# A recommendation tower: softmax weights transposed in plain block order, a shorter warm-up, and the wraps of the first block on ScalarE

## The chip, the cores and the metric

The kernel runs on one core of a Trainium2 chip. The metric is the device time of one launch in microseconds. The kernel before was timed three times: 1255.68, 1256.19 and 1256.33 us, so its median is 1256.19 us.

## The reference

1024 batch rows each have 33 embedding vectors of 128 floats, gathered from 33 tables. Every pair of fields is multiplied element by element (528 pairs), passed through a 128x128 linear layer with relu, scored against a per-row vector, and the softmax over the 528 scores weights the pair products. A small tower follows.

```python
e = jnp.stack([tbl_0[ids[:, 0]], ..., tbl_32[ids[:, 32]]], axis=1)
row, col = np.triu_indices(33, k=1)
inner = x[:, row] * x[:, col]
fm = jax.nn.relu(jnp.einsum('bpd,ad->bpa', inner, attn_W) + attn_b)
scores = jnp.einsum('ba,bpa->bp', gnn_feature, fm)
attn = jax.nn.softmax(scores, axis=1)
attn_output = jnp.einsum('bp,bpd->bd', attn, inner) * 100.0
z = jnp.concatenate([gnn_feature, attn_output], axis=1)
h = jnp.concatenate([z, r_gnn_feature], axis=1)
h = jnp.maximum(h @ W_top1 + b_top1, 0.0)
h = jnp.maximum(h @ W_top2 + b_top2, 0.0)
y = h @ W_top3
```

## The kernel before

The program is written engine by engine, and each engine runs its own list in the order of the code; semaphores tie the lists together. The batch is cut into 256 sets of 4 rows (names with `s` or `e`), 64 blocks of 4 sets (`n`, `m`), and 8 softmax tiles of 32 sets (`T`). A pair of sets `e` and `e+1` is one step of the main loop; every second step carries a "side" job for the next block.

- **TensorE** does for a set two groups of matmuls, A and B, each into three banks of PSUM (L602 in one piece, L592 to L594 as products of high and low parts). Two such groups of banks exist, so a group can only start when ScalarE's relu has emptied the one of two groups earlier. It also does the scores of a set (L638), the transposes of the next block's gathered rows (L669), and the weighted sums of an older block (L655).
- **VectorE** makes the pair products (`product`, L338), the low parts (L345), the products and sums of the weighted block (L352, L357) and the softmax steps: the maximum (L370), the scaling into `normed` (L391) and `softmax_turn`, the transposition in 32x32 blocks (L396).
- **ScalarE** does the relus (L468), the high parts (L476), the copies of the next block's fields with their wrap (L487, L488, L492), the exponentials (L523), and the fill copies into `diag` (`fill_diag`, L505).
- **GpSimd** issues the gathers: one indirect DMA for each set (L242) and one for each tile's last field (L256).

`diag` is a block-diagonal operand: partitions 32g to 32g+31 hold group g's weights. The fill copies of a tile stand behind the high part of a step and ahead of the relu of B. `diag_pieces` puts two copies of 8 sets in each of the steps with `e` modulo 32 equal to 4 and 6, and one copy of 24 sets in each of the steps 8, 10, 12 and 14. Steps 4, 8 and 12 carry side work, steps 6, 10 and 14 do not. For the last tile ScalarE fills two groups after the tower's fourth job, and VectorE fills the other two (L447).

At the start TensorE runs `WARM_UP` matmuls on the identity (L677) and only then transposes the first gathered rows: the last field (L661) and the four sets of block 0 (L682). ScalarE copies these to `last_t` and `fields` (L498, L458). VectorE then completes block 0 set by set with `wrap_first` (L309 puts in the last field, L312 repeats the first 16 fields) and forms the products. The matmuls of B of set 0 (L619) wait for all four sets' copies and wraps.

Of the kernel before, what the change touches and what calls it, by code (L numbers as in the profile page):

```python
# [4 lines left out]
BATCH, FIELDS, DIM, GNN = 1024, 33, 128, 128  # L5
# [5 lines left out]
def dlrm_tower_kernel(nc, gnn_t, ids_cols, table_base, table, w_top1, b_top1, w_top2, b_top2, w_top3, attn_w_t,  # L11
# [11 lines left out]
    P = 128  # L23
    GROUPS = 4
# [19 lines left out]
    WHOLE = 2  # L44
    WARM_UP = 40
    FINAL_LAG = 10
# [6 lines left out]
    with ExitStack() as ctx:  # L53
# [19 lines left out]
        normed = sb("normed", [P, FIELDS, KEPT])  # L73
        normed_t = sb("normed_t", [P, TSETS, FIELDS])
        diag = sb("diag", [P, TSETS, GROUPS, FIELDS])
# [229 lines left out]
        def _(dve):  # L305
            def wrap_first(v):
                to = fields[:, 0, GROUPS * v:GROUPS * (v + 1), :]
                dve.wait_ge(last_copied, 1)
                nc.vector.tensor_copy(to[:, :, KEPT:FIELDS], last_t[:, 0, GROUPS * v:GROUPS * (v + 1)].rearrange(  # L309
                    "p (g o) -> p g o", o=1)).then_inc(first_wrapped, 1)  # L310
                dve.wait_ge(first_copied, v + 1)
                nc.vector.tensor_copy(to[:, :, FIELDS:WRAPPED], to[:, :, 0:SHIFTS]).then_inc(first_wrapped, 1)  # L312

            def product(s):
                n, v = s // BSETS, s % BSETS
                if n == 0:
                    dve.wait_ge(first_copied, v + 1)
                    dve.wait_ge(first_wrapped, 2 * (v + 1))
                else:
                    dve.wait_ge(fields_copied, SIDE_COPIES * n)  # L320
# [72 lines left out]
            def softmax_turn(T):  # L393
                dve.wait_ge(normed_ready, NORM_OPS * (T + 1))
                wait(dve, diag_ready, DIAG_PIECES * T)
                nc.vector.transpose(normed_t[:, :, :].rearrange("p t i -> p i t"), normed[:, :, :]).then_inc(  # L396
                    weights_turned, 1)

# [9 lines left out]
                                    ALU.subtract).then_inc(attn_w_split, 1)  # L408
            wrap_first(0)
            product(0)  # L410
            wrap_first(1)
            product(1)
            wrap_first(2)
            wrap_first(3)
            for e in range(0, SETS, 2):
# [29 lines left out]
            for g in range(2):  # L445
                q = slice(TSETS * g, TSETS * (g + 1))
                nc.vector.tensor_copy(diag[q, :, g, :], normed_t[q, :, :]).then_inc(last_diag_ready, 1)  # L447
            for n in range(TBLOCKS * T, BLOCKS):
# [3 lines left out]
        def _(act):  # L452
            act.dma_start(base[:, :], table_base).then_inc(index_loaded, 16)

            def copy_first(v):
                act.wait_ge(first_filled, v + 1)
                bank = main_psum[:, 3 + v, :] if v < 3 else scores_psum[:, 0, :]
                nc.scalar.activation(fields[:, 0, GROUPS * v:GROUPS * (v + 1), 0:KEPT],  # L458
                                     bank[:, 0:P].rearrange("p (g j) -> p g j", g=GROUPS), ACT.Copy).then_inc(
                                         first_copied, 1)  # L460

# [38 lines left out]
            def fill_diag(T, g, sets):  # L500

                act.wait_ge(weights_turned, T + 1)
                wait(act, final_filled, TBLOCKS * T)
                q = slice(TSETS * g, TSETS * (g + 1))
                nc.scalar.activation(diag[q, sets, g, :], normed_t[q, sets, :], ACT.Copy).then_inc(diag_ready, 1)  # L505

# [68 lines left out]
        def _(pe):  # L575
# [33 lines left out]
            def main_b(s):  # L609
                if s > 0:  # L610
                    free_slot(turn_of["B", s])
                else:
                    pe.wait_ge(first_copied, BSETS)
                    pe.wait_ge(first_wrapped, 2 * BSETS)
                at = slot("B", s)
# [179 lines left out]
```

## Time and profile before

| | |
|---|---|
| median of three runs | 1256.19 us |
| time of the profiled execution | 1254.24 us |
| its span, first to last instruction | 1252.4 us |
| TensorE busy | 98% |
| VectorE busy | 89% |
| ScalarE busy | 81% |
| GpSimd busy | 36% |

The span and the time of the profiled execution differ by 1.8 us that lie around the instructions. The profile gives a time from the span's start for each instruction; an engine's busy time adds up what its instructions took, and for a wait it names what ended it. Ends of matmuls are modelled, and consecutive ones overlap in the rows, so their spacing is read from the starts.

### The profile page before, as it was taken

The numbers are of one execution on the slowest core, as the hardware profiler recorded it, in microseconds if no ns is written. First come the engines' busy times: TensorE is split into PE (matmuls) and PEld (weight loads), VectorE is DVE, ScalarE is ACT, GpSimd is POOL, SyncE is SP. The second block draws the span as 40 slices with busy tenths as digits, with TensorE's granted clock in tenths as the row PEclk, the third lists the DMA queues.
The fourth block names the chain that finished last, engine by engine and source line by source line (L and its number), as shares of the span: only waits on it lengthen the run. The fifth ranks groups of instructions, "written<-read, shape, count | busy, mean of one in ns | idle before, by whom it ended". The sixth has DMA issues, their size and how long they took to land.

```text
span 1252.4 us, 22399 instructions
## 1 busy us (share of the span) xinstructions
PE 1224.8 (98%) x9156; PEld 916.1 (73%) x9156; DVE 1110.7 (89%) x726; ACT 1010.8 (81%) x1062; POOL 448.9 (36%) x400
## 2 busy tenths in 40 slices
PE   7999999999999999999999999999999999999999
PEld 6677767777777776777777777777767777677766
DVE  4888899999999999899999999999999999999963
ACT  3788789887898888888888878888888888888762
POOL 7755432323433334332442332532332332331000
PEclk9999999999999999999999999999999999999999
DMA  3100000000000000000000000000000000000000
GB/s 97 26 18 16 14 16 12 18 13 14 18 15 15 18 14 16 18 14 14 18 16 13 18 17 11 20 16 12 18 15 12 19 18 12 16 18 10 1 1 1
DMA packets 10638, 20.79 MB, mean 17 GB/s; under 512 B 5029, under 2 KB 5802, under 8 KB 10538
## 3 DMA queue, kind: packets, MB, share of 16 engines
q0 software_dynamic: 8448, 17.32, 5.5%
q1 hardware_dynamic: 1946, 2.05, 0.6%
q8 instruction: 74, 1.21, 0.4%
q14 instruction: 26, 0.21, 0.1%
q10 hardware_dynamic: 144, 0.00, 0.0%
HBM read 19.34 MB, written 0.00 MB: 15 GB/s over the span
## 4 chain that ended last, share of the span: by engine, by line
PE 84%; DVE 11%; ACT 3%; issue 2%; DVEq 0%; POOL 0%; ACTq 0%; POOLq 0%
PE main_psum L602 21%; PE scores_psum L638 16%; PE main_psum L592 14%; PE main_psum L594 12%; PE main_psum L593 12%; DVE x L338 6%; PE main_psum L655 3%; DVE low L345 3%; PE main_psum L726 2%; PE main_psum L669 2%; ACT fm L468 1%; DVE normed_t L396 1%; ACT high L476 1%; PE main_psum L677 1%; DVE neg_max L370 0%
## 5 line engine op out<-in xcount | busy, mean ns | idle before, releaser
L468 ACT ACTIVATE fm<-main_psum,attn_bias 128x1056 f32<-128x1056 f32 x512 | 584.4, 1142 | 190.7 <-PE main_psum L594 185.6
L338 DVE TENSOR_TENSOR x<-fields 128x2112 f32<-128x2112 f32 (+1 forms) x257 | 602.1, 2346 | 78.5 <-PE main_psum L594 38.8
L242 POOL DMA_INDIRECT emb<-table,index x256 | 375.4, 1466 | 625.5 <-PE main_psum L655 564.5
L592 PE MATMUL main_psum<-high,attn_w_high 128*128 128x352 f32 x1016 | 409.3, 403 | 11.2 <-DVE low L345 10.6
L345 DVE TENSOR_TENSOR low<-x,high 128x1408 fp32r<-128x1408 f32 x254 | 400.7, 1619 | 3.9 <-ACT high L476 3.6
L602 PE MATMUL main_psum<-x,attn_w 128*128 128x352 f32 x1028 | 357.7, 470 | 9.3 <-ACT fm L468 7.5
L476 ACT ACTIVATE high<-x 128x1408 fp32r<-128x1408 f32 x254 | 348.4, 1372 | 4.6 <-DVE x L338 4.6
L594 PE MATMUL main_psum<-low,attn_w_high 128*128 128x352 f32 x1016 | 328.4, 323 | 0.0
L593 PE MATMUL main_psum<-high,attn_w_low 128*128 128x352 f32 x1016 | 327.5, 322 | 0.0
L592 PEld LDWEIGHTS main_psum<-high,attn_w_high 128*128 128x128 f32 x1016 | 191.1, 188 | 105.7 <-ACT fm L468 28.4
L638 PE MATMUL scores_psum<-fm,gnn_col 128*32 128x264 f32 x4096 | 254.4, 389 | 0.0
L602 PEld LDWEIGHTS main_psum<-x,attn_w 128*128 128x128 f32 x1028 | 181.2, 189 | 77.2 <-ACT fm L468 10.1
L593 PEld LDWEIGHTS main_psum<-high,attn_w_low 128*128 128x128 f32 x1016 | 191.5, 188 | 24.6
L638 PEld LDWEIGHTS scores_psum<-fm,gnn_col 128*32 128x32 f32 x4096 | 120.0, 109 | 99.2 <-issue 28.0
L594 PEld LDWEIGHTS main_psum<-low,attn_w_high 128*128 128x128 f32 x1016 | 190.5, 188 | 0.0
L352 DVE TENSOR_TENSOR weighted<-main_psum,fields 128x528 f32<-128x528 f32 x60 | 42.3, 706 | 33.8 <-PE main_psum L655 33.7
L655 PE MATMUL main_psum<-diag,emb 128*128 128x132 f32 x480 | 64.3, 277 | 0.2 <-ACT fm L468 0.2
L655 PEld LDWEIGHTS main_psum<-diag,emb 128*128 128x128 f32 x480 | 58.9, 190 | 2.2 <-issue 1.5
L357 DVE TENSOR_REDUCE attn_out<-weighted 128x16 f32<-128x528 f32 x64 | 45.0, 703 | 2.2
L271 POOL COPY gnn_col<-gnn 128x16 f32<-128x16 f32 x64 | 45.8, 715 | 0.0
L270 POOL MEMSET gnn_col<- 128x16 f32 x62 | 8.9, 143 | 100.3 <-PE scores_psum L638 100.3
L669 PE MATMUL main_psum<-ident,emb 128*128 128x128 f32 x252 | 40.1, 282 | 0.1
(60 smaller groups left out, 330.8 us busy)
## 6 DMA issues: line engine op xcount, KB each, us to landing
emb<-table,index POOLq DMA_INDIRECT x256, 2.9
w<-w_top SPq DMA_DIRECT2D x1, 768.0 KB, 4.5
gnn<-gnn_t SPq DMA_DIRECT2D x1, 512.0 KB, 3.5
w<-w_top SPq DMA_DIRECT2D x1, 512.0 KB, 5.4
weighted<-ids_cols SPq DMA_DIRECT2D x1, 132.0 KB, 2.3
last_emb<-table,index POOLq DMA_INDIRECT x8, 4.1
attn_w<-attn_w_t SPq DMA_DIRECT2D x1, 64.0 KB, 2.0
out<-result SPq DMA_DIRECT2D x4, 0.9 KB
```

The costliest lines, as they stand in the source:

```text
L242: nc.gpsimd.indirect_dma_start(out=emb[:, n % EMB_RING, v, :], out_offset=None, in_=table, in_offset=bass.IndirectOffsetOnAxis(ap=index[:, ...
L338: nc.vector.tensor_tensor(to.rearrange("p (g k i) -> p g k i", g=rows, k=SHIFTS), left, right, ALU.mult).then_inc(product_ready, 1)
L345: nc.vector.tensor_tensor(low[:, s % SPLIT_RING, :], x[:, s % X_RING, PLAIN:2 * HALF], high[:, s % SPLIT_RING, :].bitcast(fp32), ALU.subtr ...
L468: nc.scalar.activation(fm[:, s % FM_RING, HALF * part:HALF * (part + 1)].rearrange("p (c n) -> p c n", c=3), main_psum[:, at:at + 3, 0:CHU ...
L476: nc.scalar.activation(high[:, s % SPLIT_RING, :], x[:, s % X_RING, PLAIN:2 * HALF], ACT.Copy).then_inc(high_made, 1)
L592: nc.tensor.matmul(to, attn_w_high[:, :], h, start=True, stop=False)
L593: nc.tensor.matmul(to, attn_w_low[:, :], h, start=False, stop=False)
L594: return nc.tensor.matmul(to, attn_w_high[:, :], l, start=False, stop=True)
L602: last = nc.tensor.matmul(main_psum[:, at + c, 0:CHUNK], attn_w[:, :], x[:, s % X_RING, CHUNK * c:CHUNK * (c + 1)], start=True, stop=True)
L638: last = nc.tensor.matmul(scores_psum[TSETS * g:TSETS * (g + 1), c, 0:BANKED], gnn_col[:, n % 2, v, g, :], fm[:, s % FM_RING, cols], start ...
L655: last = nc.tensor.matmul(banks[:, v // 2, at:at + MOVING], emb[:, n % EMB_RING, v, :], diag[:, t, :, :].rearrange("p g i -> p (g i)"), st ...
L669: last = nc.tensor.transpose(main_psum[:, at, P * v:P * (v + 1)], emb[:, n % EMB_RING, v, :], ident[:, :])
```

## The change

Three things change.

1. `WARM_UP` goes from 40 to 16.
2. For block 0, VectorE only wraps set 0. Sets 1 to 3 are wrapped by ScalarE inside `copy_first`, with two more small copies each: one from PSUM for the repeated 16 fields and one from `last_t`. The counts that are waited for change accordingly.
3. `normed_t` is laid out as fields by sets in place of sets by fields. The transposition writes its output in one run; before, each element was written 33 words behind the last. The fill copies then read with a step of 32 words between fields (`"p i t -> p t i"`), where before they read runs of 33 fields. They write `diag` as before.

```diff
-    WARM_UP = 40
+    WARM_UP = 16
...
-        normed_t = sb("normed_t", [P, TSETS, FIELDS])
+        normed_t = sb("normed_t", [P, FIELDS, TSETS])
...
-            def wrap_first(v):
-                to = fields[:, 0, GROUPS * v:GROUPS * (v + 1), :]
+            def wrap_first():
+                to = fields[:, 0, 0:GROUPS, :]
...
                 if n == 0:
-                    dve.wait_ge(first_copied, v + 1)
-                    dve.wait_ge(first_wrapped, 2 * (v + 1))
+                    dve.wait_ge(first_copied, 1 + SIDE_COPIES * v)
+                    dve.wait_ge(first_wrapped, 2)
...
-                nc.vector.transpose(normed_t[:, :, :].rearrange("p t i -> p i t"), normed[:, :, :]).then_inc(
-                    weights_turned, 1)
+                nc.vector.transpose(normed_t[:, :, :].rearrange("p i t -> p (i t)"),
+                                    normed[:, :, :].rearrange("p i j -> p (i j)")).then_inc(weights_turned, 1)
...
-            wrap_first(0)
+            wrap_first()
             product(0)
-            wrap_first(1)
             product(1)
-            wrap_first(2)
-            wrap_first(3)
...
-                nc.vector.tensor_copy(diag[q, :, g, :], normed_t[q, :, :]).then_inc(last_diag_ready, 1)
+                nc.vector.tensor_copy(diag[q, :, g, :], normed_t[q, :, :].rearrange("p i t -> p t i")).then_inc(
+                    last_diag_ready, 1)
...
+                nc.scalar.activation(to[:, :, 0:KEPT], source, ACT.Copy).then_inc(first_copied, 1)
+                if v > 0:
+                    nc.scalar.activation(to[:, :, FIELDS:WRAPPED], source[:, :, 0:SHIFTS], ACT.Copy).then_inc(
+                        first_copied, 1)
+                    act.wait_ge(last_copied, 1)
+                    nc.scalar.activation(to[:, :, KEPT:FIELDS], last_t[:, 0, GROUPS * v:GROUPS * (v + 1)].rearrange(
+                        "p (g o) -> p g o", o=1), ACT.Copy).then_inc(first_copied, 1)
...
-                nc.scalar.activation(diag[q, sets, g, :], normed_t[q, sets, :], ACT.Copy).then_inc(diag_ready, 1)
+                nc.scalar.activation(diag[q, sets, g, :], normed_t[q, :, sets].rearrange("p i t -> p t i"),
+                                     ACT.Copy).then_inc(diag_ready, 1)
...
-                    pe.wait_ge(first_copied, BSETS)
-                    pe.wait_ge(first_wrapped, 2 * BSETS)
+                    pe.wait_ge(first_copied, 1 + SIDE_COPIES * (BSETS - 1))
```

On VectorE, at the start of the program, L309 and L312 are the two wraps and L338 the products of sets 0 to 3:

```order
 L312 COPY fields<-fields 128x4x16
 L338 TENSOR_TENSOR x<-fields 128x1056 x2
-L309 COPY fields<-last_t 128x4
-L312 COPY fields<-fields 128x4x16
-L338 TENSOR_TENSOR x<-fields 128x2112
-L309 COPY fields<-last_t 128x4
-L312 COPY fields<-fields 128x4x16
-L309 COPY fields<-last_t 128x4
-L312 COPY fields<-fields 128x4x16
-L338 TENSOR_TENSOR x<-fields 128x2112 x2
+L338 TENSOR_TENSOR x<-fields 128x2112 x3
```

Six small copies are gone, and the products of sets 1, 2 and 3 stand directly behind that of set 0.

On ScalarE, at the same place, in the kernel after the change (L458 is the copy of a set from PSUM, L460 and L463 are the new wraps, L472 is the first relu):

```order
L502 ACTIVATE last_t<-scores_psum 128x128
L458 ACTIVATE fields<-main_psum 128x4x32 x2
L460 ACTIVATE fields<-main_psum 128x4x16
L463 ACTIVATE fields<-last_t 128x4
L458 ACTIVATE fields<-main_psum 128x4x32
L460 ACTIVATE fields<-main_psum 128x4x16
L463 ACTIVATE fields<-last_t 128x4
L458 ACTIVATE fields<-scores_psum 128x4x32
```

The wraps of a set stand behind the copy of that set and ahead of the copy of the next; two more of them follow the last row.

On ScalarE, in a tile's fill, at the steps 8 and 10 of the main loop, in the kernel after (L472 relu, L480 high part, L509 fill copy, which was L505):

```order
L480 ACTIVATE high<-x 128x1408
L509 ACTIVATE diag<-normed_t 32x24x33
L472 ACTIVATE fm<-main_psum,attn_bias 128x1056 x3
L480 ACTIVATE high<-x 128x1408
L472 ACTIVATE fm<-main_psum,attn_bias 128x1056
L480 ACTIVATE high<-x 128x1408
L509 ACTIVATE diag<-normed_t 32x24x33
L472 ACTIVATE fm<-main_psum,attn_bias 128x1056 x3
```

Nothing moved here: the fill copies have the place and the number of elements that they had, and only their source pattern is another.

## Rows read from the trace of the kernel before

**Rows 1.** The page, engines: busy us, share of the span, instructions.

```profile
PE 1224.8 (98%) x9156; PEld 916.1 (73%) x9156; DVE 1110.7 (89%) x726; ACT 1010.8 (81%) x1062; POOL 448.9 (36%) x400
```

**Rows 2.** Chain that ended last, first 60 us: start, us, what.

```profile
1.53 10.83 PE main_psum L677 x80
...
13.30 2.42 DVE x L338 x2
...
18.70 2.37 DVE x L338
21.09 1.38 ACT high L476
...
28.54 0.27 ACT fields L488
```

**Rows 3.** Timeline, 0 to 45 us: start, us, engine, line, tiles, count.

```profile
5.28 0.94 POOL L242 DMA_INDIRECT emb<-table,index  x1 [0.31 <-issue]
...
11.67 0.33 SPq L223 DMA_DIRECT2D gnn<-gnn_t  x1
...
14.69 2.01 PE L602 MATMUL main_psum<-x,attn_w 128*128 128x352 f32 x6 [1.79 <-DVE x L338]
```

**Rows 4.** DMA issues, 0 to 30 us, with us to landing.

```profile
emb<-table,index POOLq DMA_INDIRECT x14, 2.6
```

**Rows 5.** Stretches of TensorE: us, busy (instructions), granted clock, DMA.

```profile
4.50:5.00 0.50, 0.50 (x4) 1.00 0.00 0
5.00:5.50 0.50, 0.50 (x7) 1.00 0.00 0
```

**Rows 6.** TensorE's waits, 200 to 1195 us: in total, times, longest.

```profile
PE main_psum L592 <- DVE low L345: 8.4, 13, 0.8
```

**Rows 7.** Chain that ended last, 464 to 500 us.

```profile
481.49 2.14 DVE normed_t L396
...
489.43 1.55 DVE low L345
...
491.02 0.43 PE main_psum L592
```

**Rows 8.** Groups by form: count, busy us, mean ns, idle before.

```profile
L338 DVE TENSOR_TENSOR x<-fields 128x1056 f32<-128x1056 f32 x2 | 2.4, 1254 | 0.1
L396 DVE STREAM_TRANSPOSE normed_t<-normed 128x1056 f32<-128x1056 f32 x8 | 17.0, 2128 | 0.0
L505 ACT ACTIVATE diag<-normed_t 32x792 f32<-32x792 f32 x28 | 24.5, 875 | 0.5
L505 ACT ACTIVATE diag<-normed_t 32x264 f32<-32x264 f32 x28 | 11.8, 423 | 0.5
L468 ACT ACTIVATE fm<-main_psum,attn_bias 128x1056 f32<-128x1056 f32 x512 | 584.4, 1142 | 190.7 <-PE main_psum L594 185.6 <-PE main_psum L602 3.3 <-PE main_psum L619 0.9
L523 ACT ACTIVATE weights<-scores_psum,neg_max 128x528 f32<-128x528 f32 x8 | 9.9, 1237 | 9.6 <-DVE neg_max L373 9.6
L492 ACT ACTIVATE fields<-last_t 128x16 f32<-128x16 f32 x63 | 14.8, 235 | 0.0
```

**Rows 9.** Timeline of ScalarE, steps 8, 10 and 12 of a tile.

```profile
656.55 0.88 ACT L505 ACTIVATE diag<-normed_t 32x792 f32<-32x792 f32 x1
657.74 1.14 ACT L468 ACTIVATE fm<-main_psum,attn_bias 128x1056 f32<-128x1056 f32 x1 [0.32 <-PE main_psum L594]
...
665.58 0.87 ACT L505 ACTIVATE diag<-normed_t 32x792 f32<-32x792 f32 x1
666.48 1.14 ACT L468 ACTIVATE fm<-main_psum,attn_bias 128x1056 f32<-128x1056 f32 x1
...
675.10 0.87 ACT L505 ACTIVATE diag<-normed_t 32x792 f32<-32x792 f32 x1
676.17 1.14 ACT L468 ACTIVATE fm<-main_psum,attn_bias 128x1056 f32<-128x1056 f32 x1 [0.20 <-PE main_psum L594]
```

**Rows 10.** Timeline of TensorE, first matmul of the next B, steps 8 and 10.

```profile
659.21 0.33 PE L592 MATMUL main_psum<-high,attn_w_high 128*128 128x352 f32 x1
...
667.67 0.42 PE L592 MATMUL main_psum<-high,attn_w_high 128*128 128x352 f32 x1
```

**Rows 11.** Timelines at the end, ScalarE and TensorE.

```profile
1220.33 2.21 ACT L505 ACTIVATE diag<-normed_t 32x1056 f32<-32x1056 f32 x2
1222.56 1.16 ACT L539 ACTIVATE x<-main_psum,b 128x448 f32<-128x448 f32 x2
...
1223.98 0.92 PE L726 MATMUL main_psum<-gnn,w 128*128 128x448 f32 x2
```

More of the change, by code:

```diff
@@ L305, in _ @@
         def _(dve):
-            def wrap_first(v):
-                to = fields[:, 0, GROUPS * v:GROUPS * (v + 1), :]
+            def wrap_first():
+                to = fields[:, 0, 0:GROUPS, :]
                 dve.wait_ge(last_copied, 1)
-                nc.vector.tensor_copy(to[:, :, KEPT:FIELDS], last_t[:, 0, GROUPS * v:GROUPS * (v + 1)].rearrange(
+                nc.vector.tensor_copy(to[:, :, KEPT:FIELDS], last_t[:, 0, 0:GROUPS].rearrange(
                     "p (g o) -> p g o", o=1)).then_inc(first_wrapped, 1)
-                dve.wait_ge(first_copied, v + 1)
+                dve.wait_ge(first_copied, 1)
                 nc.vector.tensor_copy(to[:, :, FIELDS:WRAPPED], to[:, :, 0:SHIFTS]).then_inc(first_wrapped, 1)
@@ L316, in product @@
                 if n == 0:
-                    dve.wait_ge(first_copied, v + 1)
-                    dve.wait_ge(first_wrapped, 2 * (v + 1))
+                    dve.wait_ge(first_copied, 1 + SIDE_COPIES * v)
+                    dve.wait_ge(first_wrapped, 2)
                 else:
@@ L457, in copy_first @@
                 bank = main_psum[:, 3 + v, :] if v < 3 else scores_psum[:, 0, :]
-                nc.scalar.activation(fields[:, 0, GROUPS * v:GROUPS * (v + 1), 0:KEPT],
-                                     bank[:, 0:P].rearrange("p (g j) -> p g j", g=GROUPS), ACT.Copy).then_inc(
-                                         first_copied, 1)
+                to = fields[:, 0, GROUPS * v:GROUPS * (v + 1), :]
+                source = bank[:, 0:P].rearrange("p (g j) -> p g j", g=GROUPS)
+                nc.scalar.activation(to[:, :, 0:KEPT], source, ACT.Copy).then_inc(first_copied, 1)
[5 more added lines that the diff above has]
+                        "p (g o) -> p g o", o=1), ACT.Copy).then_inc(first_copied, 1)
             def relu(kind, s):
```

## The prediction

> **What bounds the kernel now.** The page comes first: TensorE is busy for 98% of the span, VectorE for 89%, ScalarE for 81% [rows 1]. So most of the time only more or less TensorE work counts, or a moment in which TensorE waits. I looked for such moments in three places, one for each part of the change: the start, with the chain of waits and the timeline; the softmax of each tile, with TensorE's waits and the chain there; and the stretch of the fill copies, with the timelines of ScalarE and TensorE side by side. The reader is to see who is late in each.
>
> At the start the chain runs through the warm-up, from 1.53 us for 10.83 us, then through the first copies into VectorE's product of set 0 at 13.30, the product of set 2 at 18.70, ScalarE's high part at 21.09, and ends with the field copies of block 1, whose second is done at about 28.9 [rows 2]. In the softmax stretches VectorE is late: between 200 and 1195 us TensorE waits 8.4 us in 13 pieces for the low parts [rows 6], and in the one shown the chain passes through the transposition, 2.14 us, before it comes back to TensorE [rows 7]. In the fill stretch ScalarE is the one that has nothing to spare, as worked out below.
>
> **The start.** 24 of 40 warm-up matmuls go. Half a microsecond holds 4 records of them before 5.0 us and 7 after [rows 5], with two records to a matmul. These rows show a granted clock of 1.00 throughout, though the records come at two rates. The 24 that go are of the quick kind. Three matmuls of 352 columns take 2.01 us or somewhat less [rows 3], which makes about 0.21 us for 128 columns, so 24 of them are 5.1 us and the warm-up ends near 7.2 in place of 12.36. Then the gathers decide. Set 0's gather is issued at 5.28 [rows 3] and lands about 2.6 us later [rows 4], at 7.9; set 3 has landed by 11.67, when the queue that waited for it issues its next transfer [rows 3]. From the end of the warm-up to the product of set 0 it now takes 13.30 - 12.36 = 0.94 us [rows 2], so that product starts near 8.9, 4.4 us sooner.
>
> VectorE loses six wraps ahead of the product of set 2. Between the products' start at 13.30 and 18.70 lie 5.40 us [rows 2]; two products of 2.42 and about 2.4 fill 4.8 of them, so the wraps between cost 0.6 and the product of set 2 comes 5.0 us sooner. Their six replacements on ScalarE, at about 0.24 us each by the small copy of 16 elements [rows 8], lie in the gaps of 1.25 us between landing gathers, where ScalarE has nothing else; without that cover they would cost 1.4 us. TensorE gets to the first A when set 3 has been transposed, near 12.1 in place of 14.69 [rows 3]. The matmuls of B of set 0 wait for ten copies, done near 12.9, and not for wraps behind a product. From the high part at 21.09 to 28.9 the chain alternates between ScalarE and TensorE [rows 2] and shifts as a whole. The last field of tile 1 and block 1's gathers, which GpSimd issues as before, land before they are needed. I take **-4.7 us**, and keep -3.8 to -5.2.
>
> **The transposition.** Before, it wrote each element 33 words after the last and took 2128 ns for 1056 elements; a plain VectorE pass over 1056 elements takes 1254 ns [rows 8]. Written in one run it should cost about that, 0.87 us less. No row shows a contiguous transposition, so it may also save nothing. It is worth time where TensorE waits for a low part behind it. That happens in six tiles: the 13 waits are two for each of six tiles and one more, and the later one, 0.8 us at most [rows 6], lies behind the transposition [rows 7]. TensorE there also loses 0.27 us in its first matmul, 0.43 us against a usual step of 0.16, so 0.87 us can be won. I take 6 x 0.87 = **-5.2 us**. In tile 0's softmax no block is summed yet, and I count nothing. In the last tile the transposition lies under the tower's matmuls.
>
> **The fill copies.** This term decides. Their 264 elements take 423 ns and 792 take 875 [rows 8]: 0.86 ns for each further element. Now each element is read 32 words behind the last. No row has such a read in any length. From below it is free. From above, the nearest are strided writes. VectorE's transposition costs (2128 - 1254) / 1056 = 0.83 ns an element more than a plain pass. ScalarE's exponentials write with a step of 50 words and take 1237 ns for 528; a relu, also with a bias operand, takes 1142 for 1056, so its fixed part is 1142 - 1056 x 0.86 = 234 ns, and the exponentials cost (1237 - 234) / 528 = 1.90 ns an element, 1.04 more than contiguous. The small copy L492 writes 16 elements with a step of 49 words in 235 ns; with a fixed part of 423 - 264 x 0.86 = 196 that is 2.4 ns each, 1.54 more. So the bounds are 0 and 1.54 more for an element. I take the middle of the two long rows, **0.94 ns**: if the line change is what costs, a read changes lines as often as a write. A pair of copies of 264 then takes 0.50 us more, one of 792 takes 0.74.
>
> The Trainium skill, page "Vector Engine (DVE) Microarchitecture Reference", section on measured stream behaviour (5.2), says that a port keeps its rate only for runs of two adjacent words, and that sources stepping every element cost as much as a destination that does, 1.7 to 2.5 ns a column. The trace agrees for writes, at 1.9 ns here; no row here shows it for reads, and the rule speaks against the change. By its upper figure, as an estimate, a copy of 792 would grow by 1.3 us.
>
> What a longer copy delays is the relu of B behind it, and with it TensorE's next B, which needs those banks. In step 10 the relu starts at 666.48, 0.03 after the fill's end at 666.45, and ends at 667.62 [rows 9]; TensorE starts the next B at 667.67, with a first matmul of 0.42 us in place of 0.33 [rows 10]. There is no slack: all of the growth goes to TensorE. The steps 6 and 14 have the same pattern: 0.50 + 0.74 + 0.74 = 1.98 us a tile. In step 8 the relu waits 0.32 us for TensorE anyway, ends at 658.88, and the next B starts at 659.21 [rows 9, 10], so about 0.59 is free and 0.15 is lost. In step 12 the wait is 0.20 [rows 9], so 0.27 is lost; step 4 loses nothing. That is 2.40 us a tile and **+16.8 us** for seven tiles. TensorE doesn't make up for it, as it has no idle time there.
>
> At the end two copies of 1056 on ScalarE grow by 1.98 together. The first of the two tower copies behind them ends at about 1223.15, and TensorE's eighth tower job, which needs its bank, starts at 1223.98 [rows 11]: 0.85 is free, **+1.1 us**. VectorE's two fills there grow too, and lie under the tower.
>
> **The sum** is made on the profiled execution: 1254.24 - 4.7 - 5.2 + 16.8 + 1.1 = 1262.2 us. The median of the runs is 1.95 us above that execution, so I predict 1264.
>
> **The rivals.** *Reads with a step are free on ScalarE.* For it: a read can run ahead, and all dear rows are writes. Against it: nothing in the trace. Then only the gains are left: 1256.2 - 9.9 = 1246.3, faster. It decides below a growth of about 0.63 ns an element, where 7 x (0.33 + 0.50 + 0.50) = 9.3 us, with 0.6 in step 12 and at the end, equal the 9.9.
>
> *Reads with this step cost as much as L492's writes.* 1.54 ns more: steps 6, 10, 14 lose 3.26 us, and 4, 8 and 12 together 1.6, so 33.9 for seven tiles, 2.4 at the end: 1256.2 + 36.3 - 9.9 = 1282.6.
>
> *The transposition takes two cycles an element in any layout.* Then 2128 ns stay and the 5.2 us don't come: 1269.4. The change would not do what it says there.
>
> *TensorE is slow at the start.* After the short warm-up it does only five small transposes until 12.1. The rows before show it at both rates [rows 5], and before there was no such pause. If all its work up to the field copies ran at half rate, four groups of 1.8 us would take twice that, 7.2 us more, of which about 2 lie beside VectorE's products: the gain of 4.7 is gone, 1269. The Trainium skill, "TensorE: Matmul & The Clock Gate", Part 1, says that the clock falls to 1.2 GHz after an idle stretch; this trace shows neither a pause nor a fall.
>
> **How the numbers follow.** Growth as forecast, 0.7 to 1.2 ns: 42%, 1260 to 1271. Above 1.2: 13%, to 1283. Free or nearly: 27%, near 1246. Between: 8%. As forecast, but the transposition or the start fails: 10%, 1267 to 1274. The likeliest case's own range is 1260 to 1271; the range over the cases is 1245 to 1278, which leaves out the dearest reads and half a microsecond's worth of the cheapest. A change of 0.2% (2.5 us) is about what a measurement of this kernel tells from none. Below 1253.7 fall the free reads and half of the cases between: 0.31. Within 1253.7 to 1258.7: 0.09. Above: 0.60.
>
> **What would show it.** The fill copies' group by form: 792 elements at 1.62 us is my step, 0.87 is the first rival, 2.1 the second. The transposition at 1.25 us, and no wait of 0.8 for a low part behind it. In step 10, a wait of TensorE for the relu of 0.7 us. At the start, warm-up to about 7, product of set 0 at 8.9, field copies of block 1 at 24. I am wrong if the read is cheap, or if the relu behind a longer fill was not what TensorE needs next.

## The result, and the profile after

The kernel takes 1273.89 us after the change (median of 4 runs, 1273.66 to 1274.72) against 1255.93 us before (median of 4 runs, 1254.59 to 1256.33). The ratio is 1.0146, with a 95% interval of 1.0128 to 1.0164: slower by 18.0 us, where 7.8 us were predicted. The time lies inside the range of 1245 to 1278, but the change cost more than twice what the sum said. Of the experiments below, one of the four runs of the fills alone took 2013 us at a granted clock of 0.56, a slow execution that says nothing of the kernel; the other three lie within 0.6 us.

The profiled execution after took 1274.72 us with a span of 1272.9 us, 20.5 us longer than the span before. That is more than 18.0 because this execution lies 0.8 us above its median and the one before lies 1.7 us below its own.

The page first, in the same columns as [rows 1]:

```profile
PE 1229.6 (97%) x9108; PEld 913.8 (72%) x9108; DVE 1104.5 (87%) x720; ACT 1039.2 (82%) x1068; POOL 444.8 (35%) x400
```

ScalarE is busy 28.4 us longer. VectorE is busy 6.2 us less. TensorE, which was to do 24 matmuls less, is busy 4.8 us longer.

To split 20.5 us by place I use one mark that both programs have in every block: the start of the first field copy (L487 before, L491 after). For block 1 it lies at 27.94 before and 33.15 after. The gap is 5.2 us there and still 5.2 at the tenth block, when the first fill begins. At the last block it is 19.3 us (1174.86 and 1194.12), and at the end 20.5. So the start costs 5.2 us, the seven tiles 14.1, and the end 1.2.

**The start.** The chain that ended last after the change:

```profile
9.02 2.01 POOL emb L242
11.03 0.30 issue
11.34 3.13 POOL emb L242
...
19.54 7.22 DMA last_emb<-table,index
26.77 0.04 issue
26.81 0.48 PE scores_psum L665
27.29 3.53 PE main_psum L623 x6
...
33.25 0.50 ACT fields L491
```

The warm-up and VectorE's products are no longer in it. It runs through GpSimd's issues of gathers, and then waits 7.22 us for the last field of tile 1, which the prediction had called early enough. GpSimd's own timeline, beside VectorE's, shows why it is late:

```profile
9.02 2.01 POOL L242 DMA_INDIRECT emb<-table,index  x1 [0.31 <-issue]
11.34 3.13 POOL L242 DMA_INDIRECT emb<-table,index  x1 [0.30 <-issue]
14.78 1.96 POOL L242 DMA_INDIRECT emb<-table,index  x1 [0.30 <-issue]
...
19.54 2.44 POOL L256 DMA_INDIRECT last_emb<-table,index  x1 [0.31 <-issue]
...
8.95 6.96 DVE L338 TENSOR_TENSOR x<-fields 128x1056 f32<-128x1056 f32 x4
18.80 2.36 DVE L338 TENSOR_TENSOR x<-fields 128x2112 f32<-128x2112 f32 x1 [2.88 <-PE main_psum L623]
```

The products now start at 8.95 in place of 13.30 [rows 2], as predicted. An issue that begins while one of them runs takes 1.96 to 3.13 us; the other gathers take 0.94 or 0.95, as those issued before the products did in the kernel before [rows 3]. Here are the last two of this group in the kernel before, the last set of block 1 and the last field of tile 1:

```profile
14.02 1.34 POOL L242 DMA_INDIRECT emb<-table,index  x1 [0.30 <-issue]
15.67 0.95 POOL L256 DMA_INDIRECT last_emb<-table,index  x1 [0.31 <-issue]
```

There the products began when all but two had been issued. The last field's issue ended at 16.62; after the change it ends at 21.98. TensorE's stretches after the change (length, busy, granted clock, DMA share, GB/s) tell the rest:

```profile
8.00:10.00 2.00, 0.63 (x2) 1.00 0.22 66
10.00:12.00 2.00, 0.47 (x1) 0.55 0.12 31
12.00:14.00 2.00, 1.38 (x3) 0.50 0.24 27
...
22.00:24.00 2.00, 0.00 (x0) 0.96 0.90 250
24.00:26.00 2.00, 0.00 (x0) 0.50 1.06 386
26.00:28.00 2.00, 1.19 (x3) 0.50 0.55 149
```

TensorE has two pauses, and in each its granted clock falls from 1.00 to 0.50, which is 1.2 GHz. In the second pause the DMA engines are full: these are the tower's weights, issued from 20.87 on, beside the small gather that everybody waits for. In the first pause TensorE waits for set 3, whose issue was the first to be stretched.

**The tiles.** The groups by form, to hold against [rows 8]:

```profile
L509 ACT ACTIVATE diag<-normed_t 32x792 f32<-32x792 f32 x28 | 46.4, 1657 | 0.5
L509 ACT ACTIVATE diag<-normed_t 32x264 f32<-32x264 f32 x28 | 19.2, 687 | 0.5
...
L396 DVE STREAM_TRANSPOSE normed_t<-normed 128x1056 f32<-128x1056 f32 x8 | 10.2, 1273 | 0.0
...
L444 DVE COPY diag<-normed_t 32x1056 f32<-32x1056 f32 x2 | 2.1, 1072 | 0.1
```

A fill copy of 792 elements grew by 0.78 us and one of 264 by 0.26, which is 0.99 ns an element. The transposition fell from 2128 to 1273 ns. TensorE's waits between 200 and 1215 us, against [rows 6]:

```profile
PE main_psum L597 <- ACT fm L472: 14.8, 28, 0.8
PE main_psum L597 <- DVE low L345: 3.4, 6, 0.8
```

A wait for the relu has appeared, 28 times in seven tiles, so four in a tile. The waits for a low part fell from 13 to 6. In the tile of [rows 9, 10] they stand in the steps 6, 10, 12 and 14. The pattern of step 10 is the one of these rows, now with a wait that shows (timelines of ScalarE and TensorE):

```profile
677.35 1.62 ACT L509 ACTIVATE diag<-normed_t 32x792 f32<-32x792 f32 x1
679.00 2.18 ACT L472 ACTIVATE fm<-main_psum,attn_bias 128x1056 f32<-128x1056 f32 x2
...
680.19 0.43 PE L597 MATMUL main_psum<-high,attn_w_high 128*128 128x352 f32 x1 [0.73 <-ACT fm L472]
```

**The end**, against [rows 11]:

```profile
1239.57 4.07 ACT L509 ACTIVATE diag<-normed_t 32x1056 f32<-32x1056 f32 x2
1243.66 1.69 ACT L544 ACTIVATE x<-main_psum,b 128x448 f32<-128x448 f32 x3
...
1244.34 1.02 PE L730 MATMUL main_psum<-gnn,w 128*128 128x448 f32 x2 [0.96 <-ACT x L544]
```

Two fills take 4.07 us in place of 2.21, and TensorE waits 0.96 us for the tower copy behind them.

### The profile page after: what moved, and what is told of

It reads as the page before. It is cut to its first block, busy times and chain, and to the rows that moved or that the text cites. A ratio compares the mean times of both kernels' runs of the same rounds, so it can differ in the third digit from the quotient of the medians.

```text
span 1272.9 us, 22303 instructions
## 1 busy us (share of the span) xinstructions
PE 1229.6 (97%) x9108; PEld 913.8 (72%) x9108; DVE 1104.5 (87%) x720; ACT 1039.2 (82%) x1068; POOL 444.8 (35%) x400
## 3 DMA queue, kind: packets, MB, share of 16 engines
q1 hardware_dynamic: 1946, 2.05, 0.5%
## 4 chain that ended last, share of the span: by engine, by line
PE 70%; ACT 16%; issue 6%; DVE 6%; POOL 1%; DMA 1%; ACTq 0%; DVEq 0%
PE main_psum L607 17%; PE main_psum L597 13%; PE scores_psum L642 13%; PE main_psum L599 10%; PE main_psum L598 10%; ACT high L480 6%; ACT fm L472 5%; ACT diag L509 4%; DVE x L338 3%; PE main_psum L659 3%; DVE low L345 2%; PE main_psum L730 2%; PE main_psum L673 2%; POOL emb L242 1%; ACT fields L491 1%
## 5 line engine op out<-in xcount | busy, mean ns | idle before, releaser
L472 ACT ACTIVATE fm<-main_psum,attn_bias 128x1056 f32<-128x1056 f32 x512 | 581.4, 1141 | 181.6 <-PE main_psum L599 173.8
L338 DVE TENSOR_TENSOR x<-fields 128x2112 f32<-128x2112 f32 (+1 forms) x257 | 601.8, 2345 | 93.4 <-PE main_psum L599 42.7
L242 POOL DMA_INDIRECT emb<-table,index x256 | 370.9, 1449 | 643.5 <-PE main_psum L659 582.5
L480 ACT ACTIVATE high<-x 128x1408 fp32r<-128x1408 f32 x254 | 348.4, 1372 | 1.4 <-DVE x L338 1.4
L509 ACT ACTIVATE diag<-normed_t 32x264 f32<-32x264 f32 (+2 forms) x58 | 69.7, 1201 | 1.1
```

The source lines that it names most:

```text
L242: nc.gpsimd.indirect_dma_start(out=emb[:, n % EMB_RING, v, :], out_offset=None, in_=table, in_offset=bass.IndirectOffsetOnAxis(ap=index[:, ...
L338: nc.vector.tensor_tensor(to.rearrange("p (g k i) -> p g k i", g=rows, k=SHIFTS), left, right, ALU.mult).then_inc(product_ready, 1)
L472: nc.scalar.activation(fm[:, s % FM_RING, HALF * part:HALF * (part + 1)].rearrange("p (c n) -> p c n", c=3), main_psum[:, at:at + 3, 0:CHU ...
L480: nc.scalar.activation(high[:, s % SPLIT_RING, :], x[:, s % X_RING, PLAIN:2 * HALF], ACT.Copy).then_inc(high_made, 1)
L509: nc.scalar.activation(diag[q, sets, g, :], normed_t[q, :, sets].rearrange("p i t -> p t i"), ACT.Copy).then_inc(diag_ready, 1)
```

## The experiments

Two theories stood for the start. **Meeting:** VectorE's products, moved forward, hold up GpSimd's issues, and the last field of tile 1 comes late. **Clock:** the shorter warm-up leaves TensorE with pauses, and the lower clock behind them costs the time. For the fill copies the rival was that the step of 32 words was a special one, and that another step would be cheap.

### The two halves of the change

The transposition and the fills alone (the third part of the change, without the first two):

```diff
-        normed_t = sb("normed_t", [P, TSETS, FIELDS])
+        normed_t = sb("normed_t", [P, FIELDS, TSETS])
...
-                nc.scalar.activation(diag[q, sets, g, :], normed_t[q, sets, :], ACT.Copy).then_inc(diag_ready, 1)
+                nc.scalar.activation(diag[q, sets, g, :], normed_t[q, :, sets].rearrange("p i t -> p t i"),
+                                     ACT.Copy).then_inc(diag_ready, 1)
```

> The kernel before with the layout of normed_t and the strided fill copies alone; warm-up and wraps as before. If the two parts of the change are independent, this holds the growth that the marks of the main loop show after the start: 14.0 us between the first and the last field copies, and 1.2 us at the end, so 1256 + 15.3 = 1271 us. A rival says that the late start of the changed kernel spoils the later phases (ScalarE and VectorE out of step); then this is clearly under 1268.

Measured: 1270.05 us against 1255.51, ratio 1.0116 (1.0096 to 1.0136), so +14.5 us.

The start alone (the first two parts of the change, with the old transposition and fills):

```diff
-    WARM_UP = 40
+    WARM_UP = 16
...
-            wrap_first(0)
+            wrap_first()
             product(0)
-            wrap_first(1)
             product(1)
-            wrap_first(2)
-            wrap_first(3)
...
```

> The kernel before with 16 warm-up matmuls and ScalarE's wraps, and the old layout. If the parts are independent: 1256 + 5.2 = 1261 us, with field copies of block 1 near 33 us in place of 27.9. My forecast had 1251. Slow gathers (over 1.5 us each) should be seen from 8.9 us on, when VectorE starts its products, and the gather of the last field of tile 1 should land near 27.

Measured: 1259.88 us against 1255.51, ratio 1.0037 (1.0025 to 1.0050), so +4.4 us. The two halves add to 18.9, close to the 18.0 of the whole. What was to win 4.7 us loses about as much.

### The parts of the start

The shorter warm-up alone:

```diff
-    WARM_UP = 40
+    WARM_UP = 16
```

> The kernel before with 16 warm-up matmuls, wraps left on VectorE. Theory A (products that start early slow down GpSimd's gathers, and the last field of tile 1 lands behind the weight loads): the whole loss of the start is here, 1260 to 1262 us. Theory B (the ScalarE wraps are what is late): 1252 us, a gain.

Measured: 1259.23 us, ratio 1.0021 (1.0004 to 1.0037). Two of its seven runs took 1252.6 and 1252.8 us, the others 1258 to 1259.8. The profiled execution was one of the quick ones, and there the last field's issue began just ahead of a product:

```profile
17.62 0.94 POOL L242 DMA_INDIRECT emb<-table,index  x1 [0.30 <-issue]
18.87 0.94 POOL L256 DMA_INDIRECT last_emb<-table,index  x1 [0.30 <-issue]
```

Its first field copy of block 1 lies at 25.90, 2.0 us earlier than before. That product ran from 19.23, and the issue was over at 19.81. The same program gains or loses by how its issues fall against the products.

The wraps on ScalarE alone, with 40 warm-up matmuls: the edit is the second part of the change.

> The kernel before with ScalarE's wraps and 40 warm-up matmuls. Theory A: products start at 13.3 us as before, so the gathers are as before, and the three pairs of wraps taken off VectorE give up to 0.6 us: 1255.5 us. Theory B: about 1260 us.

Measured: 1255.99 us, ratio 0.9999 (0.9990 to 1.0009). No difference in the median. But its profiled execution, the slowest of its ten (1258.17 us), shows the same loss with 40 warm-up matmuls:

```profile
16.18 3.14 POOL L256 DMA_INDIRECT last_emb<-table,index  x1 [0.30 <-issue]
```

The last field landed 9.1 us after this issue began, beside the weights issued from 17.57 on, and block 1's first field copy started at 31.68. The old order of issues was near the edge before anything was moved.

### Is it VectorE that stretches the issues?

The kernel before with three more multiplications on VectorE while it had nothing to do. Their result is never used.

```diff
+            for slot_of in range(X_RING):
+                nc.vector.tensor_tensor(x[:, slot_of, 0:16 * P].rearrange("p (k n) -> p k n", k=16),
+                                        attn_w[:, :].unsqueeze(1).to_broadcast([P, 16, P]),
+                                        attn_w[:, :].unsqueeze(1).to_broadcast([P, 16, P]),
+                                        ALU.mult).then_inc(dummy_done, 1)
+            dve.wait_ge(dummy_done, X_RING)
```

> The kernel before, 40 warm-ups, with three extra VectorE multiplications of 2048 elements, written to x and not used, between its weight split (4.3 us) and its first wrap. They end near 11, ahead of TensorE's warm-up, so they delay nothing themselves. Theory A (VectorE's multiplications hold up GpSimd's gather issues): the gathers issued between 5 and 11 us take 1.9 to 3.1 us in place of 0.95, and set 3's lands 3 to 5 us later than 11.67. Theory C (the gathers are slow because TensorE or ScalarE runs beside them, or because of the transfers themselves): 0.95 us as before.

Measured once: 1259.72 us beside 1256.03. GpSimd's timeline and VectorE's:

```profile
5.25 2.18 POOL L243 DMA_INDIRECT emb<-table,index  x1 [0.30 <-issue]
7.73 1.90 POOL L243 DMA_INDIRECT emb<-table,index  x1 [0.30 <-issue]
9.93 1.90 POOL L243 DMA_INDIRECT emb<-table,index  x1 [0.30 <-issue]
12.13 0.94 POOL L243 DMA_INDIRECT emb<-table,index  x1 [0.31 <-issue]
...
4.32 6.69 DVE L411 TENSOR_TENSOR x<-attn_w 128x2048 f32<-128x2048 f32 x3
```

The three issues that began while a multiplication ran took about twice as long, and the next one, after 11.01, took 0.94 again. Nothing else was changed, so the meeting is shown. An issue took 1.0 to 1.2 us more here.

The price follows a rule that the traces bear out: an issue takes its 0.94 us plus what is left, when it begins, of the VectorE product that is running. In the changed kernel the single product of 18.80 ends at 21.16. The last field's issue began at 19.54, so 1.62 us were left; the rule gives 2.56 and 2.44 were measured. The four multiplications from 8.95 (two for set 0, one each for sets 1 and 2) begin at 8.95, 10.13, 11.30 and 13.57 and end at 15.91. For the issues at 9.02, 11.34 and 14.78 the rule gives 2.05, 3.17 and 2.07; 2.01, 3.13 and 1.96 were measured. An issue that begins before a product isn't stretched by it: in the kernel before, that of 12.77 took 0.94 us though the first product began at 13.29, inside it. The rule was read off these rows; no run was made to test it.

### Is it the late field that costs the time?

The start alone, with the tower's weights held back until the last field of tile 1 has landed:

```diff
             block_landed(sp, 1)
+            sp.wait_ge(last_gathered[1], 16)
```

> start_only, in which the queue waits for the last field of tile 1 before it sends the tower's weights. Theory A1 (that gather lands late because the weight loads share the transfer engines): it lands 2.6 us after its issue in every run, the runs scatter by under 1 us, and the median falls from 1259.9 to 1255 to 1257. If only its late issue matters, nothing changes.

Measured: 1255.53 us against 1256.03, ratio 1.0001 (0.9991 to 1.0010), and 4.4 us below the start alone. Its ten runs lie between 1255.34 and 1257.33, a scatter of 2.0 us where under 1 was expected. The profiled executions of the two kernels hardly differ (1256.85 and 1257.06), because that of the start alone was its quickest: its field landed 2.79 us after its issue began, not after 7.22 as in the changed kernel.

Of its slower runs there is no trace, but an estimate. In the ten profiled executions with the old transposition and fills, the span is the start of block 1's first field copy plus 1224.2 to 1225.0 us, and the time is 1.8 us more. The other five runs of the start alone took 1259.56 to 1260.22, so their field copies started near 33.5, as in the changed kernel (33.15). In the two profiled executions the field landed early, and the copies still started at 30.73 and 30.51, 2.6 to 2.8 us later than before: that part is the late issue and the slow matmuls behind the wait. The rest comes with a landing beside the weights. The last field landed 1.5 to 2.3 us after its issue's end where the weights were not moving yet (the kernel before, the start alone, this run and the next), and 4.4 to 6.0 us after it where they were (the changed kernel, the extra multiplications, the wraps alone).

The start alone, with the last field issued ahead of block 1's gathers:

```diff
-            gather_block(1)
             gather_last(1)
+            gather_block(1)
```

> start_only, in which GpSimd gathers the last field of tile 1 ahead of block 1 and not behind it. It is then issued near 11.2 and lands near 17, before TensorE wants it; block 1's last set is issued near 19.5 and lands near 22.5 at the latest, unless the weight loads get ahead of it. They can't, since they wait for block 1. Theory A: field copies of block 1 near 26 and 1253 to 1256 us. If the slow clock of TensorE were the loss, it would stay near 1259.

Measured: 1251.03 us against 1256.03, ratio 0.9962 (0.9948 to 0.9976). This is 8.9 us below the start alone, for two lines exchanged. GpSimd's issues are as long as they were; only another one now meets the products:

```profile
8.97 2.00 POOL L242 DMA_INDIRECT emb<-table,index  x1 [0.30 <-issue]
11.28 3.13 POOL L256 DMA_INDIRECT last_emb<-table,index  x1 [0.30 <-issue]
14.71 1.97 POOL L242 DMA_INDIRECT emb<-table,index  x1 [0.30 <-issue]
...
24.45 0.63 PE L671 MATMUL main_psum<-ident,emb 128*128 128x128 f32 x4 [2.74 <-DMA emb<-table,index]
```

TensorE still waits, 2.74 us, now for the last set of block 1, and the field copies start at 25.12 in place of 30.73 in the start alone.

The same exchange in the kernel before, with 40 warm-up matmuls:

> The kernel before with its 40 warm-ups and VectorE's wraps, and only the gather of tile 1's last field put ahead of block 1. Tells whether the gain of start_last_first is the order alone or needs the early start. In the kernel before the late gather lands near 18.5, before TensorE wants it, in its profiled execution, and block 1's last would land 1.2 us later, also before it is wanted: 1255 to 1256 us.

Measured: 1255.64 us, ratio 1.0000 (0.9990 to 1.0010). By itself the exchange wins nothing; it only removes a loss that the change made.

### The clock, and the meeting without it

The start alone with the exchange, the fastest kernel so far, and four matmuls on the identity behind each of the first three transposes of block 0, so that TensorE has no long pause:

```diff
                 nc.tensor.transpose(bank[:, 0:P], emb[:, 0, v, :], ident[:, :]).then_inc(first_filled, 1)
+                if v < BSETS - 1:
+                    for _ in range(4):
+                        nc.tensor.matmul(main_psum[:, 0, 0:P], ident[:, :], ident[:, :], start=True, stop=True)
```

> start_last_first with four identity matmuls behind each of the first three transposes of block 0, so that TensorE is not at rest between 7 and 12 us. If the slow clock at 12 to 16 us is on the path, the granted clock stays at 1.0 there and the time falls by 1 to 2 us to about 1249.5. If block 1's gathers set the end of the start anyway, 1251.

Measured: 1251.72 us, ratio 0.9969 (0.9958 to 0.9980), no better than without them. The stretches of TensorE in both, first without and then with the extra matmuls:

```profile
12.00:16.00 4.00, 3.45 (x8) 0.57 0.49 145
...
24.00:28.00 4.00, 3.55 (x19) 0.71 0.70 180
```

```profile
12.00:16.00 4.00, 4.00 (x15) 1.00 0.58 164
...
24.00:28.00 4.00, 4.00 (x46) 1.00 1.03 353
```

The clock stayed at full speed, but the medians don't show a gain. Its profiled execution (1248.93 us) was its quickest, with field copies at 22.91 in place of 25.12, and in it too TensorE waits for block 1's last set, 1.75 us. That set was issued at 19.36 in place of 21.47, as the issues fell otherwise against the products. So what these traces differ by is again the issues; a small gain by the clock in some runs stays possible.

The other way round, the start alone with VectorE's products held until GpSimd has issued three gathers of block 1:

```diff
+                if v == 2:
+                    nc.gpsimd.memset(marker[:, :], 0.0).then_inc(third_issued, 1)
...
+            dve.wait_ge(third_issued, 1)
             wrap_first()
```

> The short warm-up and the wraps of block 0 on ScalarE, with the old transposition and fills, and VectorE's products of block 0 held back until GpSimd has issued three gathers of block 1 (near 13.7 us); nothing is left out. If the loss of the start is the meeting of the products with GpSimd's issues, these take 0.95 us each again up to there, the last field of tile 1 lands earlier, and the kernel takes about 1255 to 1256 us (the held products cost block 0 no more than it has to spare). If the loss is the pause of TensorE and the clock that falls with it, nothing is won by that: about 1260 us.

Measured: 1254.28 us against 1256.01, ratio 0.9987 (0.9978 to 0.9997), 5.6 us below the start alone, and its ten runs lie within 0.22 us. The issues are back at their old length:

```profile
11.52 0.95 POOL L244 DMA_INDIRECT emb<-table,index  x1 [0.30 <-issue]
12.77 0.94 POOL L244 DMA_INDIRECT emb<-table,index  x1 [0.30 <-issue]
...
15.27 1.04 POOL L258 DMA_INDIRECT last_emb<-table,index  x1 [0.30 <-issue]
```

TensorE pauses here too, between 12 and 16 us, at a granted clock of 0.50, and its first group of six matmul records takes 3.43 us as in the start alone; still the time is won.

```profile
12.00:14.00 2.00, 0.03 (x1) 0.50 0.58 166
```

So the meeting decides. The clock has a share, but as a consequence. The chain of the start alone, and then that of this kernel, show the same six records behind the last field:

```profile
24.87 3.53 PE main_psum L621 x6
```

```profile
23.69 2.06 PE main_psum L627 x6
```

That is 1.5 us of the 2.65 us by which the two kernels' field copies are apart (30.73 and 28.08). Holding the products removes the loss and keeps no gain: 28.08 is the place of the copies in the kernel before (27.94).

### The changed kernel with the exchange

The same two lines exchanged in the whole changed kernel:

> The changed kernel whole, with one move: the last field of tile 1 is gathered ahead of block 1 in place of behind it; nothing is left out. If the start's loss is the late landing of that field, the start wins back what it won in the run with the old fills (8.9 us), and the kernel takes about 1265 us, still slower than before by the strided fills. If the start's loss in the changed kernel has another source, less comes back: 1269 us or more.

Measured: 1267.16 us against 1256.01, ratio 1.0085 (1.0068 to 1.0102). That wins back 6.7 of the 18.0 us, and 7.4 in the span (1265.5 us), which lies between the 8.9 and the 5 us that the two theories gave. The first field copy of block 1 starts at 24.91, 3.0 us earlier than before and 8.2 earlier than in the changed kernel; the second (37.17 against 44.94) has given 0.5 of that back. The start's loss is repaired and turned into a gain; what is left is the fills' price. The gain is 3.0 and not 4.7, as TensorE now waits 2.71 us for block 1's last set, whose issue is stretched too.

### The parts of the tiles

The contiguous transposition with fills that read runs, from the transposition's output as it lies. The weights then stand in the wrong order, so the output is not the reference's.

```diff
-                nc.scalar.activation(diag[q, sets, g, :], normed_t[q, :, sets].rearrange("p i t -> p t i"),
+                nc.scalar.activation(diag[q, sets, g, :], normed_t[q, :, :].rearrange("p i t -> p (i t)").rearrange("p (t i) -> p t i", i=FIELDS)[:, sets, :],
```

> fill_only, but the fill copies read runs of 33 words from the plainly written normed_t and so take the wrong weights: the last step's output is not the reference's. It has the quick transposition (1.27 us) and no read with a step. My forecast's term: 5.2 us under the kernel before, about 1251. If TensorE's waits behind the transposition were not what it costs, under 2 us less, 1254 or more.

Measured: 1250.98 us against 1255.64, ratio 0.9964 (0.9950 to 0.9978), so -4.7 us, and in the span -4.5 (1247.9 against 1252.4). TensorE's waits for low parts are down from 13 to 7:

```profile
PE main_psum L594 <- DVE low L345: 3.7, 7, 0.6
```

The strided reads with the old transposition, again with weights in the wrong order:

```diff
-                nc.scalar.activation(diag[q, sets, g, :], normed_t[q, sets, :], ACT.Copy).then_inc(diag_ready, 1)
+                nc.scalar.activation(diag[q, sets, g, :], normed_t[q, :, :].rearrange("p t i -> p (t i)").rearrange("p (i t) -> p t i", t=TSETS)[:, sets, :], ACT.Copy).then_inc(diag_ready, 1)
```

> The kernel before with its slow transposition, whose fill copies read with a step of 32 words and so take the wrong weights: the output is not the reference's. It has the growth of the copies alone. If growth passes on to TensorE as in the forecast, with the measured 0.26 us for 264 and 0.78 for 792 it loses 0.53 + 0.78 + 0.78 + 0.19 + 0.31 = 2.6 us a tile, 18.2 in seven tiles, and 1.2 at the end: 1275. If ScalarE's delay also makes later stages wait, more than 1278.

Measured: 1275.82 us against 1255.64, ratio 1.0165 (1.0148 to 1.0182). Its span is 20.4 us over that of before. With 1.2 for the end, 19.2 are left for seven tiles, 2.74 us each. By the starts of the fill copies in the tile of [rows 9], the steps 6, 8, 10 and 12 lost 0.50, 0.22, 0.73 and 0.47 us, and the field copies behind step 14's fill came another 0.73 later.

A step of 33 words in place of 32, in the kernel with the transposition and fills alone:

```diff
-        normed_t = sb("normed_t", [P, FIELDS, TSETS])
+        normed_t = sb("normed_t", [P, FIELDS, TSETS + 1])
```

> fill_only with 33 words between the fields of normed_t in place of 32, so that the fill copies read with a step of 33 words, like the old transposition wrote. If a step of a power of two is what is dear (a bank), a copy of 792 falls from 1657 ns towards 875 and the time to 1256 or below. If any step across lines costs the same, 1.6 us and 1270.

Measured: 1269.88 us, ratio 1.0114 (1.0097 to 1.0131), no different from 1270.05.

```profile
L505 ACT ACTIVATE diag<-normed_t 32x792 f32<-32x792 f32 x28 | 47.5, 1695 | 0.5
...
L396 DVE STREAM_TRANSPOSE normed_t<-normed 128x1056 f32<-128x1056 f32 x8 | 10.2, 1273 | 0.0
```

The copy is even a little longer. The step of 32 is not special. And the transposition keeps its 1273 ns when its runs are only 32 words long.

## Why the prediction was wrong

**The start is the step that failed.** It said -4.7 us and measured +5.2 in the traces, 9.9 us off, and +4.4 in the medians of the start alone. Its first links held or nearly so: the warm-up ended at 7.7 (near 7.2 was said), the products started at 8.95 (8.9 was said), and set 3 was transposed at 12.62 (near 12.1 was said). The link that failed is the sentence that the last field of tile 1 and block 1's gathers, "which GpSimd issues as before, land before they are needed". I moved VectorE's products by 4.4 us and did not ask what else runs where they went. There five gathers and the last field were still to be issued. Three of the gathers were stretched, which moved the last field's issue by 3.9 us. The last field's own issue was stretched from 0.95 to 2.44, by the next product at 18.80 us. Together this made the field late and put its landing beside the weight transfers: 26.77 in place of about 18.3. The Trainium skill, page "SBUF — State Buffer", section "Who interferes with whom", says that a VectorE instruction with two inputs in SBUF contends with a GpSimd instruction that reads SBUF. The trace agrees, as far as an issue of a gather is such an instruction (its row numbers stand in `index`, in SBUF): such a product makes an issue of 0.94 us one of 1.9 to 3.1. The same section tells of a probe in which `tensor_tensor` did not stall a DMA; here it does.

The rival "TensorE is slow at the start" said that the gain would be gone, and so came nearer than the sum; but its cause, the clock, is the smaller part of the loss, 1.5 us, and follows from the wait for the late field. Of the pause that this wait makes it said nothing. In the first pause the clock fell too, and the first group took 3.5 us from its start to the next group's (12.89 to 16.41) in place of the 1.8 that the sum reckoned with. In every trace with the products moved forward this lies beside the wait for the gathers, but it bounds what was to be won. In the quick execution of the shorter warm-up alone, TensorE reached the last field only 0.58 us before it landed, and the copies started at 25.90; without that wait they would start near 25.3 (an estimate), 2.6 us earlier than before and not 4.7. The prediction's reason against this rival, that the trace before shows no pause, was misread: it has one of 1.79 us [rows 3], at a clock of 1.00.

**The transposition was right.** 1273 ns were measured and 1254 predicted; -5.2 us were predicted and -4.7 measured in the kernel that has this part alone. The waits for low parts went from 13 to 7, as one of two in each of six tiles should.

**The fill copies were right in kind and sized too low.** Growth was 0.99 ns an element where I took 0.94. With 0.26 and 0.78 us for the two lengths my own slack arithmetic gives 2.09 + 0.19 + 0.31 = 2.59 us a tile; the run with the strided reads alone shows 2.74, and 2.40 was forecast. So 0.19 a tile comes from the size of the growth and 0.15 from slack that I read as too large. It is the slack of step 12, where the measured growth was to cost 0.31 us and cost 0.47. In seven tiles that makes 2.4 us more than the 16.8. The rivals at both bounds fell: reads with a step are not free, and they don't cost 1.54 ns more.

**The end was right**: +1.2 measured, +1.1 predicted.

**The sum** on the profiled executions was +8.0 and is +20.5: 9.9 of the 12.5 us between are the start, 2.4 the tiles (with the transposition's part), 0.1 the end. That the time lies inside the range is luck: the upper part of the range was there for dearer reads. The case that came is the one given 10%, "the transposition or the start fails", 1267 to 1274, and it came by a mechanism that the prediction didn't have.

## What to carry to other kernels

When an engine's work moves forward in time, list what every other engine does in the stretch it moves into, GpSimd's DMA issues first: the start's loss came from an engine that the change did not touch. When several small transfers are issued one after another, issue first the one whose consumer comes first, and keep large loads out of the way until it has landed; here that order alone was worth 8.9 us once the warm-up was short, and nothing before. A layout that makes one pass cheaper (0.86 us on VectorE) is no gain when eight copies on an engine with no slack each pay for it (2.7 us).

The start alone with that exchange, 1251.03 us, is the fastest kernel here that computes the reference, 0.4% below the kernel before.

## What the runs showed of the hardware

- ScalarE's reads with a step of 32 words cost (1657 - 687) / 528 = 1.84 ns for each further element, against 0.86 in runs. VectorE's copy of 1056 elements with the same read went from 702 to 1072 ns, which adds 0.35 ns an element where ScalarE's adds 0.99. I had not expected the two engines to differ.
- VectorE's products hold up GpSimd's gather issues, and not the other way round: an issue that began inside a product went from 0.94 us to as much as 3.13, longer by what was left of that product, while three sets' products took 6.96 us, 2.32 each, no more than the median of 2.35 for one in the kernel before.
- A small gather landed 1.5 to 2.3 us after the end of its issue in the traces where the weights were not moving yet, and 4.8 us after it (26.77 against 21.98) when their transfers (250 to 386 GB/s) ran beside it.
- With a short warm-up alone the kernel's own times scatter by 7 us from run to run (1252.64 to 1259.76), and with the products held they lie within 0.22 us.
